# The first queries go through masks straight into their block buffer, with idle transposes around their product

## The edit

The `queries` program writes the first group's queries with ScalarE directly into `q_bd`: per 128 channels two activations, whose scale and bias are masked per partition (`half_scale`, `half_bias`), so that each half gets its own heads' rows and zeros elsewhere. Group 1's queries go by DMA from `q_t` in SBUF to `q_bd`. 18 transposes of the identity stand ahead of the turning of the first rows and 10 behind the queries' product; nothing reads what they write. In the second program the products of the last position come after the second batch's keys, and all six `turn_tiles` use one bank and come later: two with the scores of batches 2 and 3, four between the first group's values. Two zero fills of GpSimd move into the first program. The diff, cut to its core:

```diff
@@ queries(): GpSimd, VectorE
-                nc.gpsimd.memset(q_bd[:, :, :, :], 0.0).then_inc(prepared, 1)
-                pool.wait_ge(prepared, 3)
+                nc.gpsimd.memset(q_bd[:, 1], 0.0).then_inc(prepared, 1)
+                nc.gpsimd.memset(al_wide[:, :, :, :], 0.0).then_inc(prepared, 1)
+                nc.gpsimd.memset(bd2[:, :, :, :], 0.0).then_inc(prepared, 1)
+                pool.wait_ge(prepared, 5)
...
+                dve.wait_ge(c_in, 32)
+                v.tensor_tensor(half[:, :], quad_mask[:, 0:2], quad_mask[:, 2:4], ALU.add).then_inc(scaled, 1)
                 dve.wait_ge(w_in, len(weights) * 16)
                 v.tensor_scalar(bq_s[:, :], bq[:, :], SCALE, None, ALU.mult).then_inc(scaled, 1)
+                dve.wait_ge(scaled, 2)
+                v.tensor_scalar(half_scale[:, :], half[:, :], SCALE, None, ALU.mult)
+                for m in range(NC):
+                    ins = v.tensor_scalar(half_bias[:, m, :], half[:, :], bq_s[:, m:m + 1], None, ALU.mult)
+                ins.then_inc(scaled, 1)
...
                 roots(1, G, NG)
-                dve.wait_ge(c_in, 32)
                 v.tensor_reduce(head_mask[:, :], ident[:, :].rearrange("p (h d) -> p h d", d=DH), AX.X, ALU.add).then_inc(normed, 1)
@@ queries(): ScalarE, TensorE
-                act.wait_ge(scaled, 1)
+                act.wait_ge(scaled, 3)
                 for m in range(NC):
                     act.wait_ge(q_made, m + 1)
+                    for j in range(2):
+                        nc.scalar.activation(q_bd[:, 0, m * G:(m + 1) * G, j * LQ:(j + 1) * LQ],
+                                             q_ps[:, m, 0:P].rearrange("p (b q) -> p b q", b=G), ACT.Identity,
+                                             bias=half_bias[:, m, j:j + 1], scale=half_scale[:, j:j + 1])
                     nc.scalar.activation(q_t[:, :, m, :], q_ps[:, m, :].rearrange("p (g n) -> p g n", g=G), ACT.Identity,
                                          bias=bq_s[:, m:m + 1], scale=SCALE).then_inc(q_kept, 1)
-                act.wait_ge(inv_made, 2)
-                nc.scalar.activation(root[:, G:NG], inv[:, G:NG], ACT.Sqrt).then_inc(root_made, 1)
+                    if m == 0:
+                        act.wait_ge(inv_made, 2)
+                        nc.scalar.activation(root[:, G:NG], inv[:, G:NG], ACT.Sqrt).then_inc(root_made, 1)
             def _(pe):
                 pe.wait_ge(c_in, 32)
+
+                def keep_busy(n, bank):
+
+                    for i in range(n):
+                        nc.tensor.transpose(bank[:, 0:P], ident[:, :], ident[:, :])
+
+                keep_busy(18, q_ps[:, 0, :])
                 for g in range(G):
...
                     for c in range(NC):
                         mm = nc.tensor.matmul(q_ps[:, m, :], wq[:, c, m * P:(m + 1) * P], x_nt[:, c, :], start=(c == 0), stop=(c == NC - 1))
                     mm.then_inc(q_made, 1)
+                keep_busy(10, turned_ps[:, 0, :])
@@ fused_layer(): SyncE
                 def load_queries(g):
                     if g >= 2:
                         sp.wait_ge(s_made, (g - 1) * G)
-                    qv = q_dram[:, g:g + 1].rearrange("p o r q -> p (o r) q")
+                    qv = q_t[:, 1].rearrange("p c (b q) -> p (c b) q", b=G) if g == 1 else q_dram[:, g:g + 1].rearrange("p o r q -> p (o r) q")
                     for at in range(0, P, DH):
                         j = at // DH % 2
-                        if g or at < P // 2:
-                            sp.dma_start(q_bd[at:at + DH, g % 2, :, j * LQ:(j + 1) * LQ], qv[at:at + DH]).then_inc(bd_in[g % 2], 16)
+                        sp.dma_start(q_bd[at:at + DH, g % 2, :, j * LQ:(j + 1) * LQ], qv[at:at + DH]).then_inc(bd_in[g % 2], 16)
...
+                load_queries(1)
                 sp.wait_ge(q_out, 16)
-                load_queries(0)
-                load_queries(1)
                 sp.wait_ge(widened, 1)
                 sp.dma_start(vl_dram, vl_wide[:, :, :]).then_inc(vl_out, 16)
@@ fused_layer(): TensorE
                         else:
-                            pe.wait_ge(tiles_kept, (NG - G) // 2)
+                            pe.wait_ge(lt_spread, 1)
...
-                    if b == 0:
-                        pe.wait_ge(bd_in[g % 2], (g // 2 + 1) * (16 * P // DH))
+                    if b == 0 and g:
+                        pe.wait_ge(bd_in[g % 2], (g + 1) // 2 * (16 * P // DH))
...
                     mm.then_inc(lv_made, 1)
+
+                def last_products():
                     for c in range(NC):
                         nc.tensor.matmul(e_ps[:, 0:D], bv_b[:, c, :], wo[:, c, :], start=(c == 0), stop=False)
                     nc.tensor.matmul(e_ps[:, 0:D], ones[:, :], bo[:, :], start=False, stop=True)
...
                 def turn_tiles(i):
 
                     pe.wait_ge(normed, 2 * i + 2)
-                    if i < 2:
-                        pe.wait_ge((widened, lt_spread)[i], 1)
+                    if i:
+                        pe.wait_ge(tiles_kept, i)
                     else:
-                        pe.wait_ge(tiles_kept, i - 1)
+                        pe.wait_ge(widened, 1)
                     for j in range(2):
                         for c in range(NC):
                             at = (2 * i + j) * D + c * P
-                            mm = nc.tensor.transpose((o_ps, e_ps)[i % 2][:, c * D + j * P:c * D + (j + 1) * P], x_n[:, at:at + P], ident[:, :])
+                            mm = nc.tensor.transpose(o_ps[:, c * D + j * P:c * D + (j + 1) * P], x_n[:, at:at + P], ident[:, :])
...
-                        if k == -1:
-                            turn_tiles(b + 2)
+                        if k == -1 and b >= 2:
+                            turn_tiles(b - 2)
...
+                        if k == -1 and b == 0:
+                            last_products()
...
                     if nxt == 0:
                         for b in range(G):
                             values(nxt, b)
+                            turn_tiles(b + 2)
 
                 key(0, 0, 0)
                 key(0, 0, 1)
                 last_values()
-                turn_tiles(0)
-                turn_tiles(1)
                 for k in STEPS:
                     step(k)
@@ fused_layer(): ScalarE
-                def spread_first_queries():
-                    act.wait_ge(q_out, 16)
-                    for at in range(P // 2, P, DH):
-                        j = at // DH % 2
-                        act.dma_start(q_bd[at:at + DH, 0, :, j * LQ:(j + 1) * LQ],
-                                      q_dram[at:at + DH, 0:1].rearrange("p o r q -> p (o r) q")).then_inc(bd_in[0], 16)
-
                 def keep_tiles(i):
 
                     act.wait_ge(tiles_made, i + 1)
-                    nc.scalar.activation(x_nt[i // 2][:, :, i % 2 * D:(i % 2 + 1) * D], (o_ps, e_ps)[i % 2][:, :].rearrange("p (c n) -> p c n", c=NC),
+                    nc.scalar.activation(x_nt[i // 2][:, :, i % 2 * D:(i % 2 + 1) * D], o_ps[:, :].rearrange("p (c n) -> p c n", c=NC),
                                          ACT.Copy).then_inc(tiles_kept, 1)
 
                 def keep_last_values(i):
@@ -1087,6 +1095,8 @@
 
...
                 def keep_later_queries(i):
                     act.wait_ge(q_made, i + 1)
+                    if i == 0:
+                        act.wait_ge(q_out, 16)
                     n, m = i // NC, i % NC
...
-                        if k == -1:
-                            keep_tiles(b + 2)
+                        if k == -1 and b >= 2:
+                            keep_tiles(b - 2)
...
                     if nxt == 0:
                         for b in range(G):
                             keep_values(nxt, b)
+                            keep_tiles(b + 2)
 
                 keep_key(0, 0, 0)
                 keep_key(0, 0, 1)
-                spread_first_queries()
-                keep_tiles(0)
-                keep_tiles(1)
                 for k in STEPS:
@@ fused_layer(): VectorE
                         j0=lambda: largest(nxt, (0,)), j1=lambda: largest(nxt, (1,)), j2=lambda: largest(nxt, (2,)),
                         j3=lambda: largest(nxt, (3,)), j5=lambda: add_bias_of_projection(first)))
+                    if nxt == 0:
+                        spread_last_products()
                     sums_above(k, low, range(4))
...
+                def spread_last_products():
+                    dve.wait_ge(lt_made, 1)
+                    for c in range(NC):
+                        v.tensor_tensor(vl_heads[:, c], e_ps[:, D + c * B:D + (c + 1) * B].unsqueeze(2).to_broadcast([P, B, P // DH]),
+                                        head_mask[:, :].unsqueeze(1).to_broadcast([P, B, P // DH]), ALU.mult)
+                    v.tensor_copy(row[:, :], e_ps[:, 0:D]).then_inc(lt_spread, 1)
...
-                normalise_tiles(range(G, 2 * G))
+                normalise_tiles(range(G, NG))
                 dve.wait_ge(lv_made, 1)
                 for t in range(T):
```

(23 more changed lines are left out.)

## The computation

```python
# x: (64, 32, 256), ctx: (64, 257, 256), 16 heads of 16, all float32
x = x + cross_attention(layernorm(x), ctx, ctx)      # q = ln(x) @ Wq + bq; scores = q k^T / 4; sparsemax over the 257 keys
x = x + causal_self_attention(layernorm(x))          # softmax over 32
x = x + experts(layernorm(x))                        # 8 experts, the likeliest one taken
```

## Where the time went without the edit

| | |
|---|---|
| time, median of 3 runs | 799.17 us (792.12, 799.17, 801.62) |
| the profiled execution's own time / its span | 794.88 us / 793.1 us |
| mean granted TensorE clock of the span | 0.98 |
| PE (TensorE matmul) busy | 717.5 us, 90% of the span |
| DVE (VectorE) busy | 684.0 us, 86% |
| ACT (ScalarE) busy | 595.8 us, 75% |
| POOL (GpSimd) busy | 101.7 us, 13% |
| chain that ended last | PE 58%, DVE 25%, ACT 7% of the span |
| context loads `ctx_sb<-in_ctx_t`, 1028 KB each | 5.2 us from issue to landing (median) |

### Profiler output for the unedited kernel

The page is one execution under the profiler, slowest core; times in us unless marked ns, Lnnn a source line. Parts: engine busy times, 40 slices in busy tenths (PEclk is TensorE's granted clock), DMA queues, the critical chain, the costliest instruction groups (busy, mean ns, idle before and its releaser), DMA issues.

```text
span 793.1 us, 22075 instructions
## 1 busy us (share of the span) xinstructions
PE 717.5 (90%) x7295; PEld 513.6 (65%) x7295; DVE 684.0 (86%) x3011; ACT 595.8 (75%) x2010; POOL 101.7 (13%) x365
## 2 busy tenths in 40 slices
PE   4889987888999999999999999999999967988896
PEld 2566555666767777777777676777777754756552
DVE  5699999989799999999999999999999999533553
ACT  2445999889888788888879888888788867876320
POOL 1100001101102111102011111101111102110110
PEclk9999999999999999999999999999999989999998
DMA  7212152121110302030303021211200000000000
GB/s 275 51 60 69 56 173 94 51 65 19 39 44 9 79 12 76 13 78 11 79 10 78 13 73 17 57 34 15 74 11 17 13 15 15 12 13 3 8 7 17
DMA packets 73898, 36.76 MB, mean 46 GB/s; under 512 B 67305, under 2 KB 69746, under 8 KB 71602
## 3 DMA queue, kind: packets, MB, share of 16 engines
q1 hardware_dynamic: 71760, 34.03, 16.2%
q10 hardware_dynamic: 2018, 1.25, 0.5%
HBM read 25.55 MB, written 4.46 MB: 38 GB/s over the span
## 4 chain that ended last, share of the span: by engine, by line
PE 58%; DVE 25%; ACT 7%; issue 3%; SPq 2%; POOL 0%; DMA 0%; DVEq 0%; ACTq 0%
DVE junk_v L1452 12%; PE expert_ps L911 9%; PE quad_ps L638 8%; PE quad_ps L654 7%; PE quad_ps L749 5%; PE z_ps L803 3%; PE z_ps L824 3%; PE o_ps L764 3%; PE quad_ps L911 2%; PE quad_ps L677 2%; DVE top L1406 2%; ACT s_sb L1158 2%; PE z_ps L852 2%; PE z_ps L785 2%; PE z_ps L810 1%
## 5 line engine op out<-in xcount | busy, mean ns | idle before, releaser
L1452 DVE SCALAR_TENSOR_TENSOR junk_v<-s_sb,tau 128x257 bf16<-128x257 f32 x512 | 221.6, 481 | 1.1
L1158 ACT ACTIVATE s_sb<-s_sb,neg 128x257 f32<-128x257 f32 x256 | 133.6, 537 | 4.2 <-POOL neg L527 4.1
L1150 ACT ACTIVATE junk_a<-s_sb,neg 128x257 bf16<-128x257 f32 x256 | 128.6, 507 | 0.0
L638 PE MATMUL quad_ps<-ctx_sb,wk 128*128 128x257 f32 x448 | 109.7, 388 | 1.3 <-ACT s_sb L1107 1.3
L1452 DVE SCALAR_TENSOR_TENSOR junk_v<-s_sb,low 128x257 bf16<-128x257 f32 x256 | 109.7, 483 | 0.6
L1406 DVE MAX8 top<-s_sb 128x8 f32<-128x257 f32 x256 | 96.3, 413 | 2.4 <-ACT s_sb L1107 2.2
L911 PE MATMUL expert_ps<-f_w_exp,f_xt 128*128 128x512 f32 x192 | 96.8, 627 | 0.3 <-ACT f_xt L1221 0.3
L638 PEld LDWEIGHTS quad_ps<-ctx_sb,wk 128*128 128x128 f32 x448 | 83.1, 195 | 13.9 <-ACT s_sb L1107 3.2
L654 PE MATMUL quad_ps<-wv,ctx_sb 128*128 128x256 f32 x352 | 87.7, 392 | 1.3 <-ACT a_t L1115 1.3
L1115 ACT ACTIVATE a_t<-quad_ps 128x512 f32<-128x512 f32 x128 | 69.7, 605 | 17.4 <-PE quad_ps L749 17.3
L1107 ACT ACTIVATE s_sb<-quad_ps 128x516 f32<-128x516 f32 x128 | 70.1, 608 | 14.8 <-PE quad_ps L677 14.2
(11 more groups left out here) (200 smaller groups left out, 1305.8 us busy)
## 6 DMA issues: line engine op xcount, KB each, us to landing
ctx_sb<-in_ctx_t SPq DMA_DIRECT2D x16, 1028.0 KB, 5.2
x_sb<-in_x SPq DMA_DIRECT2D x4, 512.0 KB, 5.7
f_w_exp<-in_w_exp SPq DMA_DIRECT2D x1, 2048.0 KB, 9.6
al_wide<-al_t SPq DMA_DIRECT2D x128, 1.0 KB
out_x<-f_acc SPq DMA_DIRECT2D x16, 128.0 KB, 3.4
q_bd<-queries SPq DMA_DIRECT2D x124, 16.0 KB, 1.9
f_bd<-f_q SPq DMA_DIRECT2D x112, 16.0 KB, 1.9
o_t<-o_sb SPq DMA_DIRECT2D x104, 16.0 KB
```

The costliest lines, as they stand in the source:

```text
L638: mm = nc.tensor.matmul(key_bank(g, m)[:, 0:LK], wk[:, c, m * P:(m + 1) * P], ctx_sb[:, g % 2, b, c, :], start=(c == 0), stop=(c == NC - 1))
L1150: nc.scalar.activation(junk_a[:, r % JUNK, :], s_sb[:, g % 3, r // T, r % T, 0:LK], ACT.Relu, bias=neg4[:, g % 2, r:r + 1], accum_out=f4[: ...
L1158: ins = nc.scalar.activation(row, row, ACT.Relu, bias=neg5[:, g % 2, r:r + 1], accum_out=weight_sum[:, g % 2, r:r + 1])
L1452: newton.post(v.scalar_tensor_tensor(junk_v[:, r % JUNK, :], row, t[:, 0, r:r + 1], row, ALU.is_gt, ALU.mult, accum_out=total[:, 0, r:r + 1]))
```

## On the chip

New time over old: 0.9919, so faster.

The changed kernel takes 788.08 us (median of 15 runs, 786.83 to 795.93), the kernel before 797.31 us (median of 15, 792.12 to 801.62). The ratio is 0.9919, 95% interval 0.9892 to 0.9946: 0.8% faster, about 6.5 us by the ratio and 9.2 us by the medians. The profiled execution took 787.96 us with a span of 786.2 us, against 794.88 and 793.1 before. Ten of the 15 runs took 786.83 to 789.31 us at a mean granted TensorE clock of 0.980 to 0.985, the other five 791.01 to 795.93 us at 0.972 to 0.976.

What follows compares the result with a forecast made beforehand. The prediction took one opening chain to set the pipeline's start, with TensorE and VectorE nearly full afterwards. First scores 9.3 us earlier, less 0.8 given back, made about 8.5 us: 790 us, range 782 to 796.

Steps and rivals of the forecast that it cites:

- The clock: Queries' product in the first program: idle transposes raise the clock from half rate, so it ends some 2.5 us earlier.
- the prediction named this as a risk: Opening, ahead of the queries' product: the 28 transposes, about 0.24 us each, delay the product; part of the strongest other side.
- The end of the first program: VectorE takes the later tiles' root between the evacuations; less new evacuations and masks, 2.3 us earlier, near 18.2 us.
- The keys at full rate: Keys right after the queries' product: 3.53 us at half rate against 1.90 later; full rate gives 1.6 us.
- The first scores: Start of the pipeline: with DMAs, last products and turned tiles out of the way, near 21 us, 9.3 us earlier.
- What is given back: First group's scores and values: last products now stand behind the first scores; 23.5 us should become about 24.3.
- about 2 us at full rate: Duration forecast for the last position's products, moved from ahead of the first scores to behind them.
- the four tiles moved into the values' gaps: First group's values: four turned tiles go into gaps left while ScalarE empties the bank, 0.61 us.
- A shift of the start should reach the end almost whole.: Whole pipeline after the first scores: TensorE and VectorE are nearly full, so an earlier start carries through to the end.
- The other side that the prediction named: Clock still falls between programs, transposes delay the product, later half-rate stretches eat the gain: about 803 us; no separate chance.

## Afterwards

### Why the prediction was right, and where a term was off

**The main cause.** The kernel got 0.8% faster (ratio 0.9919, 0.9892 to 0.9946) because the first scores start at 21.55 us instead of 30.21 and the second group's at 46.57 instead of 53.69. The work is the same (TensorE busy 717.6 us against 717.5) and merely starts 7.1 us sooner once the first group is through. All three parts are needed. Taken out one at a time, the start of the first scores moves back by 3.6 us (idle transposes, start at 25.17 us), 2.8 us (masks, with the first group's queries by DRAM again, 24.39) and 7.0 us (order, 28.57, of which about 1.6 us is a chance half-rate stretch). That is more than the 8.7 us gained together: the parts lie partly beside each other, so that taking out one lets another work become the last to end. In time too each of these kernels gave up a part of the gain: 0.9951 (0.9932 to 0.997) without the idle transposes, 0.9993 (0.9963 to 1.0023) without the masks, 0.9983 (0.9959 to 1.0007) with the old order.

**The clock.** The prediction said that idle transposes would raise the clock during the queries' product and save 2.5 us. The product took 3.67 us instead of 6.51 and ended at 15.9 us instead of 18.1, 2.2 us earlier. In the kernel before the recorded granted clock rises at 17.35 us, with TensorE working from 9.12 us on; in the changed one at 11.67 us, with TensorE working from 5.85 us on. The 18 transposes ran until 9.95 us, into the turning of the first rows, and pushed its start from 9.12 to 9.75 us and the product's from 11.62 to 12.23; the prediction named this as a risk and had no term for it in its sum. The Trainium skill, "TensorE: Matmul & The Clock Gate", Part 1: The HAM clock gate, puts it so: "the default state is throttled, and activity releases the throttle." The rows agree: where TensorE worked earlier, the recorded rise came earlier.

**The end of the first program.** Forecast: 2.3 us earlier. The keys behind it started at 18.64 us instead of 20.51, 1.9 us earlier. VectorE's wait for the later tiles' root fell from 3.38 to 0.28 us, as argued, and its last operation there ended at 17.5 us instead of 20.0. The last to end is now ScalarE, which empties the queries' product until 17.81 us; the keys follow 0.8 us later, and they do so in a second profile of the changed kernel too (18.24 and 19.08 us). Part of its work are the masked writes: with the queries by DRAM and the product started at 12.82 us, as in that second profile, the keys started at 18.42 us instead of 19.08.

**The keys at full rate.** Forecast 1.6 us, measured 1.55 (3.53 to 1.98). It hangs on the 10 transposes behind the product: in the one profile without them TensorE idled 3.27 us, half rate was granted from 18.0 to 24.8 us, the keys took 3.77 us and the first scores came at 24.45 us.

**The first scores.** Forecast near 21 us, 9.3 us earlier; measured 21.55, 8.7 us earlier.

**What is given back: the term that was too small.** The prediction let the first group's scores and values grow by 0.8 us in all: the last products' "about 2 us at full rate", less two turned tiles, and, by its terms, nothing for the four tiles moved into the values' gaps. That stretch grew from 23.48 us (30.21 to 53.69) to 25.02 us (21.55 to 46.57), by 1.5 us. The last products took 2.6 us (24.02 to 26.63 us), as long as before (25.06 to 27.68), when they already ran at full rate; the first batch's step grew by 1.5 us, from 3.58 to 5.08, since the products also cover TensorE's wait of 0.56 us for the keys' evacuation there. The second batch's step, which lost its turned tile, shrank by 0.4 us, from 3.59 to 3.19. The values' gaps took three of their four turned tiles; behind the last values the sixth stood in the open, and the values grew by 0.4 us (from 9.87 us, 43.82 to 53.69, to 10.30, 36.27 to 46.57). With the right size the sum is 8.7 less 1.5, 7.1 us, which is the lead of the second group's scores; the measured ratio gives 6.5 us.

**The time itself.** The forecast was 790 us and the kernel took 788.08. That the two are this close is partly luck: the forecast was made from a median of 799.17 us over 3 runs, from which its sum of 8.5 us gives 790.7, while 15 runs of the kernel before have 797.31. The gain by the ratio is 6.5 us (4.3 to 8.6 by its interval), where 8.5 were forecast.

**"A shift of the start should reach the end almost whole."** In the first profile of the changed kernel the lead fell from 7.1 to 5.2 us and was 5.7 us at the last store; in the second it rose from 6.7 to 8.9 and was 8.2 us there. The profile of the kernel before, against which the lead is measured, has such a stretch of its own at 208.5 us, where VectorE waited 3.74 us for TensorE; at the same place it waited 4.16 us in the changed kernel's first profile, with a stretch at 202.8 us, and 2.06 us in its second, with none there. The step holds within about 2 us, which is what TensorE's half-rate stretches move: the first profile has three in the first 210 us (at 124.3, 161.9 and 202.8 us), the second two (at 101.3 and 169.6 us). The Trainium skill, "TensorE: Matmul & The Clock Gate", Part 1: The HAM clock gate, calls the number of slow matmuls at a kernel's start "run-variable" for one and the same kernel. The traces agree: TensorE had started 26 operations ahead of the first recorded rise in both of these profiles, and 15 with the old order of the second program, whose first program is the same. The later stretches vary in the same way. The other side that the prediction named, that further half-rate stretches eat the whole gain, did not come about, but its mechanism is real: in the kernel before with the idle transposes alone, 2.8 us of earlier scores were gone again after a stretch at 26.1 to 32.9 us. That was the slowest of its 12 runs; the ratio of all is 0.998 (0.9951 to 1.0009).

**What the granted clock explains.** With the queries by DRAM the first scores come 2.8 us later than in the changed kernel, but the ratio is 0.9993 (0.9963 to 1.0023) against 0.9919, which is more than 2.8 us of 790. The mean granted clock of each run tells most of the rest. The six runs at 0.98 or more, the profiled one among them, have a median of 789.80 us; the kernel before beside them has 794.25 us in its 32 such runs, so they are 4.5 us faster. The changed kernel's second series, on another chip, is 6.5 us faster by the same measure (787.70 us in 6 runs against 794.21 in 7), which leaves 2.1 us for the masks. The other six runs with the queries by DRAM, below 0.98, have a median of 795.3 us. Why half of them fell below is open.

**What stays open.** Whether the idle transposes themselves bring on more half rate later. On one chip 15 of the 36 runs of kernels with them were below 0.98, and 4 of the 47 without them; on the other 3 of 12 with them and 4 of 11 without. No run separates this from chance or from the chip. The 10 transposes behind the product are shown to work in one trace alone: without them the start was late there (24.45 us), yet the ratio is 0.9911 (0.9877 to 0.9946), and three of the six runs took 784.24 to 788.74 us, like the changed kernel's. Nothing was run with the masks or the new order as the only change, nor with GpSimd's two zero fills put back, though the trace of the kernel before shows no engine waiting for them.

### What to carry to other kernels

In a pipeline whose engines are full from the first group on, look for everything that stands ahead of its first full step: an operand that takes a round trip through DRAM, products that are only needed later, and a first program that runs at the lower clock. Take them away together, because each hides behind the others: alone the idle transposes brought nothing that the ratio of all runs could tell, and without the new order masks and transposes together brought about 0.2% (by the interval at most 0.4%). Work moved from ahead of the start into the full stretch costs its whole duration, unless a gap is named that takes it.

### What the runs showed of the hardware

- Whether the granted clock falls after a pause of TensorE does not follow from the pause's length alone. Between the programs it stayed at full rate after 1.65, 1.49 and 1.28 us of idling and half rate was granted during or soon after pauses of 2.26, 2.27 and 3.27 us; but with the queries by DRAM TensorE stood idle for 2.99 us ahead of the first scores and the clock stayed at 1.00.
- Half rate is also granted in the middle of the pipeline, behind shorter pauses and while TensorE is busy: at 202.8 us it is busy 3.40 of 3.40 us at 0.50 of the clock, and the longest of its pauses just before was 1.14 us (until 201.81 us). It executes 13 matmuls, and the other profile of the same program, at full rate and in another part of its work, executes 48 in the same time.
- The first recorded rise of the granted clock came 5.8 and 6.1 us after TensorE's first work in two profiles of one program, and 3.3 us after it in a third with the same first program.
- Two profiles of one program differed by 2.5 us in span (786.2 and 783.7 us) and by 3.7 us in the start of group 5's search.
